# The PV product of a fused decoder layer is issued right behind the scores of its step

### What is the reference?

```python
scores = jnp.einsum('bhqd,bhkd->bhqk', q * scale, k * scale)
weights = jax.nn.softmax(scores.astype(jnp.float32), axis=-1).astype(scores.dtype)
out = jnp.einsum('bhqk,bhkd->bhqd', weights, v)
out = out.transpose(0, 2, 1, 3).reshape(b, s, HEADS * DIM_HEAD)
return out @ Wo
...
x = _layernorm(x + _L0_attn_ref(x, ...), axis=-1)
x = _layernorm(x + _L0_xattn_ref(ctx_2048, x, L0_xattn_b, itok_Bx1_68_817), axis=-1)
x = _layernorm(x + _L0_ffn_ref(x, ...), axis=-1)
```

### What was edited?

The block of eight lines that issues PV for unit n - 3 moves up in TensorE's program, from behind the transposes and the cross-attention's pieces to the place right behind the scores of unit n. Its waits go with it; the lists of the other engines stay as they are.

```diff
@@ -1171,6 +1171,18 @@
                     pe.wait_ge(s["tl_done"], 2 * stage + 2)
                     t_of = lambda T: T[:, stage % TS, half, :, :].rearrange("d h k -> d (h k)")
                     split_mm(bank[S_BANK[n % 2]][:, :], XTh[:, c], XTl[:, c], t_of(Th), t_of(Tl)).then_inc(s["s_full"], 1)
+                k = n - PV_LAG
+                if 0 <= k < NU:
+                    grp, u, half = unit(k)
+                    pe.wait_ge(s["pt_done"], k + 1)
+                    pe.wait_ge(s["v_done"], k + 1)
+                    if u == 0 and half == 0 and grp:
+                        pe.wait_ge(s["y_added"], grp)
+                    for j in range(HU):
+                        ins = mm(bank[ACC][:, half * D:(half + 1) * D], PTs[:, k % 3, j * P:(j + 1) * P],
+                                 VP[:, k % 3, j * D:(j + 1) * D], start=u == 0 and half == 0 and j == 0,
+                                 stop=u == UB - 1 and j == HU - 1, skip_group_check=True)
+                    ins.then_inc(s["pv_full"], 1)
                 if 0 <= f < NF:
                     expert_in(f, 0)
                 xs = scores(n)
@@ -1224,18 +1236,6 @@
                         ins.then_inc(s["px_full"], 1)
-                k = n - PV_LAG
-                if 0 <= k < NU:
-                    grp, u, half = unit(k)
-                    pe.wait_ge(s["pt_done"], k + 1)
...
-                    ins.then_inc(s["pv_full"], 1)
                 for x in xs[1:]:
                     cross_scores(x)
```

### Where does the old version spend its time?

How to read it: one execution, slowest core, us unless ns; L and a number is a source line. 1 busy time by engine, 2 the same in 40 slices (tenths; PEclk the granted TensorE clock), 3 DMA queues, 4 the chain that set the end, 5 groups by cost and what they waited for, 6 DMA issues and landing times.

```text
span 288.3 us, 6304 instructions
## 1 busy us (share of the span) xinstructions
PE 251.7 (87%) x2146; PEld 227.8 (79%) x2146; DVE 206.0 (71%) x518; ACT 173.6 (60%) x547; POOL 134.2 (47%) x202
## 2 busy tenths in 40 slices
PE   8878989996998999999798896699969999799791
PEld 7656779985887878888587785599959998799691
DVE  5865856777676886677775678848897769876862
ACT  2457676775784768877588655257635775344351
POOL 4113643524381247632758533576626545552432
PEclk9999999999999999999999999579995999999996
DMA  5990015255157002300305003400000000000000
GB/s 166 232 260 2 12 29 158 82 122 156 49 140 245 0 3 84 87 0 2 84 15 155 2 5 88 144 21 2 2 3 2 22 2 0 20 1 2 10 10 18
DMA packets 24999, 17.58 MB, mean 61 GB/s; under 512 B 4286, under 2 KB 24008, under 8 KB 24392
## 3 DMA queue, kind: packets, MB, share of 16 engines
q1 hardware_dynamic: 23352, 16.66, 22.1%
q10 hardware_dynamic: 1616, 0.53, 0.9%
HBM read 11.69 MB, written 5.25 MB: 59 GB/s over the span
## 4 chain that ended last, share of the span: by engine, by line
PE 44%; DVE 23%; ACT 10%; issue 7%; DMA 7%; POOL 6%; SPq 1%; ACTq 1%; POOLq 0%; DVEq 0%
PE bank L1251 8%; PE bank L1032 8%; PE bank L1034 7%; PE bank L1033 7%; ACT EX L638 5%; PE bank L1235 5%; PE bank L1038 3%; DVE PTs L924 2%; DVE SG L866 2%; DMA WQ<-in_L_attn_Wq 2%; DMA QP<-q_rows 2%; PE bank L1208 2%; PE bank L1120 2%; DVE NMX L847 2%; POOL EX L488 1%
## 5 line engine op out<-in xcount | busy, mean ns | idle before, releaser
L488 POOL TENSOR_TENSOR EX<-EX,RCP 128x512 f32<-128x512 f32 x32 | 33.5, 1048 | 74.7 <-DVE RCP L972 74.6
L638 ACT ACTIVATE EX<-bank,NMX 128x128 f32<-128x128 f32 x128 | 45.1, 368 | 12.3 <-DVE NMX L847 12.1
L1251 PE MATMUL bank<-WD,HT 128*128 128x128 f32 x256 | 37.5, 292 | 3.6 <-ACT WY L631 3.1
L596 ACT ACTIVATE Th<-bank 128x512 fp32r<-128x512 f32 x32 | 19.1, 598 | 31.3 <-PE bank L1034 31.0
L1251 PEld LDWEIGHTS bank<-WD,HT 128*128 128x128 f32 x256 | 33.5, 204 | 4.2 <-issue 3.5
L618 ACT ACTIVATE SG<-bank 128x512 f32<-128x512 f32 x32 | 19.2, 599 | 27.2 <-PE bank L1034 27.1
L1235 PE MATMUL bank<-VP,PTs 128*128 128x128 f32 x256 | 34.6, 278 | 0.0
L866 DVE SCALAR_TENSOR_TENSOR SG<-SG,bank 128x512 f32<-128x512 f32 x32 | 21.8, 682 | 17.0 <-ACT SG L618 17.0
L497 POOL TENSOR_TENSOR Z<-WY,Z 128x256 f32<-128x256 f32 x28 | 20.5, 732 | 26.8 <-ACT WY L631 26.6
L1235 PEld LDWEIGHTS bank<-VP,PTs 128*128 128x128 f32 x256 | 31.1, 192 | 0.0
L631 ACT ACTIVATE WY<-bank,WT 128x128 f32<-128x128 f32 x64 | 19.9, 367 | 15.8 <-DVE WT L832 14.2
(11 more groups left out here) (177 smaller groups left out, 761.2 us busy)
## 6 DMA issues: line engine op xcount, KB each, us to landing
k_rows<-KT SPq DMA_DIRECT2D x12, 192.0 KB, 2.6
KP<-k_rows SPq DMA_DIRECT2D x4, 576.0 KB
q_rows<-QT SPq DMA_DIRECT2D x12, 192.0 KB, 2.4
QP<-q_rows SPq DMA_DIRECT2D x4, 576.0 KB
GUD<-in_L_ffn_gate_w SPq DMA_DIRECT2D x4, 256.0 KB, 5.5
GUD<-in_L_ffn_up_w SPq DMA_DIRECT2D x4, 256.0 KB, 4.5
GUD<-in_L_ffn_down_w SPq DMA_DIRECT2D x4, 256.0 KB, 4.6
WV<-in_L_attn_Wv SPq DMA_DIRECT2D x1, 512.0 KB, 10.7
```

Of the source, the lines that this page charges most:

```text
L488: g.tensor_tensor(e, e, RCP[:, n % 4, :, None].broadcast_to([P, HU, P]), ALU.mult).then_inc(s["p_norm"], 1)
L638: ins = a.activation(EX[:, n % 3, j * P:(j + 1) * P], bank[S_BANK[n % 2]][:, j * P:(j + 1) * P], ACT.Exp, bias=NMX[:, n % 4, j:j + 1], acc ...
L1251: ins = mm(to[:, h2 * D:(h2 + 1) * D], HT[:, f % 2, i, h2 * P:(h2 + 1) * P], WD[:, e, i, :], start=i == 0, stop=i == 1)
```

### How fast was the old version?

| | |
|---|---|
| median of 3 runs | 290.52 us (287.26 to 398.17) |
| the profiled execution's own time | 290.39 us |
| its span | 288.3 us |
| TensorE matmul (PE) | 251.7 us busy, 87% |
| VectorE (DVE) | 206.0 us, 71% |
| ScalarE (ACT) | 173.6 us, 60% |
| GpSimd (POOL) | 134.2 us, 47% |
| mean granted TensorE clock | 0.962 |
| chain that ended last, by engine | PE 44%, DVE 23%, ACT 10%, issue 7%, DMA 7%, POOL 6% |

### What did the forecast say?

The prediction took TensorE to bound the attention steps: about 17 us of new waits for VP, less 5 us replacing existing waits, leaves about 12 us more, 302.5 us, with 295.5 to 310 us as the range.

### Faster or slower?

Run time went up by 9.3%.

The changed kernel takes 315.92 us (314.57 to 318.96, 4 runs) against 290.37 us before (the median with a fourth run added): a ratio of 1.0934, 95% interval 1.0804 to 1.1063. It is slower by 25.6 us. One run before took 398.17 us; the median does not hang on it, and in two later sets of 13 runs the kernel before took 287.78 to 293.62 us. The profiled execution took 315.72 us, its span is 313.9 us at a mean granted clock of 0.966, against 0.962 before.

The account below looks back on a forecast made before the run.

Parts of the forecast that it names:

- TensorE bounds the attention steps, and no work is added: Attention steps: TensorE's matmuls stand nearly without a gap, a quiet step takes about 3.7 us, and the change takes no work away.
- The direction, slower because PV now needs copies made only just before: PV in the attention steps: it needs its copies right behind the next scores; chance 0.84 for slower by over 2%.
- The copy that sets the wait: ScalarE's list in a step: t, exponentials, then VP, which comes too late for PV; TensorE stands still some 0.8 us.
- the prediction's own working, with PV ready at 50.61 us: Quiet step: scores move up to 49.83 us, PV stands ready 0.78 us later at 50.61, VP ends at 51.43.
- the second, later step: Step with more cross-attention work in between: PV ready at 120.66 us, VP at 121.01, 0.35 us later.
- the 17 us forecast for VP alone: Loop PV, t, Th, exponentials, VP, PV: waits add up, about 0.6 us in some 28 steps, 17 us.
- 5 us that replace others: TensorE's existing waits, such as those for QTN: new waits replace part of them, so 5 us is taken off.
- The rival way: VP's lateness falls mostly on steps with other waits or more matmuls behind t: under 6 us, about 294 us; within 2%: 0.12.

### Why was the prediction wrong in size, and in the copy that sets it?

**TensorE bounds the attention steps, and no work is added: right.** Busy times of VectorE and ScalarE are unchanged within 1.0 us, and TensorE's gaps became the kernel's time. The start of the last unit's scores that the timelines list came 28.9 us later (182.41 against 153.53 us), of which 3.3 us were given back by the end.

**The direction, slower because PV now needs copies made only just before: right, and this is the main cause.** PV waited 30.2 us in 27 places, before in none. With PV left in its new place but multiplying the unit one step older, the kernel took 288.52 us (ratio to the kernel before 0.9961, 0.9914 to 1.0008) in place of 315.92. The place is free; the freshness of the operands is what costs. With the fresh unit, but PV moved down behind the t product and the setup products, it took 290.54 us (1.0001, 0.9952 to 1.0051).

**The copy that sets the wait, ScalarE's copy of the values (VP): the step that failed.** The prediction followed ScalarE's list (t, Th, exponentials, VP) to its end and reckoned VP 0.8 us late in a quiet step (one with little other work on TensorE). That was nearly so: 0.9 us in the like step of the changed kernel. It did not follow VectorE's list to the copy of the turned weights (PTs). There, copies that prepare keys and weights for other products (setup copies, such as KR) stand ahead of PTs, and they wait for ScalarE's half of the same setup work (such as KT), which stands behind the exponentials. So PTs is on ScalarE's way too, with one or two copies of 0.34 to 0.7 us added, and came 1.5 us late in that step. The trace of the kernel before had this already, in the same quiet step:

```profile
50.97 0.42 DVE L886 TENSOR_TENSOR KR<-bank,KT 128x256 f32<-128x256 f32 x1 [0.97 <-ACT KT L660]
51.31 0.68 DVE L924 COPY PTs<-bank 128x512 f32<-128x512 f32 x1
```

PTs ended at 51.99 us there, 0.56 us behind VP (51.43), and it ended behind VP in 22 of the 32 units; the prediction's own working, with PV ready at 50.61 us, would have given 1.4 us with it. In the second, later step that the prediction worked out, PTs ended ahead of VP.

In the changed kernel, PTs ended 16 of the waits with 18.2 us, VP only 8 with 6.8 us, and Y, the residual sum at the three changes of sequence pair, 3 with 5.2 us. With PTs put ahead of the setup copies alone the time fell to 308.29 us, and VP then ended the waits in 22 places with 17.4 us. So the 17 us forecast for VP alone were near, in fewer and longer waits; what hid behind PTs was not reckoned.

**The size, 17 us of waits less 5 us that replace others, 12 us in all: both terms too small, and a third one missing.** The wait was 1.1 us in 27 places (30.2 us), not 0.6 in 28. The other waits of TensorE shrank by 11.2 us (30.1 to 18.9), not by 5. The difference of the two, 19.0 us, is still less than the 25.6 us by which the span grew. The like steps show the rest: a step of 3.67 us (46.97 to 50.64 us before) became one of 5.13 (52.78 to 57.91), 1.46 us longer, with 1.20 us listed as wait. PV after a stop needs 0.91 us to the next product where it needed 0.81, and the listed wait begins 0.17 us after the scores have streamed through. About 0.26 us in 27 places is 7 us, an estimate from this one step, which the prediction had no term for. TensorE's listed busy time points the same way: 257.8 us against 251.7 for the same 2146 matmuls, with 3.4 us of the growth at PV (38.0 against 34.6).

**The rival way, waits under 6 us in all and 294 us: it did not come.** The later steps do have shorter waits (0.34 to 0.84 us around 130 to 150 us, away from Y), but the first fifteen are 0.9 us and more each.

**What did not explain it.** That t comes later behind an early PV was a fair rival, since with VP moved ahead of the exponentials and PTs ahead of the setup copies the changed kernel still took 304.79 us. The kernel before with those two moves alone took 298.75 us, so most of that remainder was the price of the moves; and PV in the early place with the older unit, 288.52 us, leaves the rival nothing. The clock is not the cause of the total: the mean granted clock was 0.966 after and 0.962 before. Within the run it shifted: 0.98 against 1.00 in the attention steps (30 to 196 us after, 30 to 171 us before) and 0.94 against 0.91 behind them. By these shares some 3 us went in the first part and came back in the second, an estimate; the 3.3 us given back by the end may be these.

### What carries over to other kernels?

An instruction that waits for several engines must be followed up every one of their lists, to the point where its operand is made, past everything that stands ahead of it there; the list that looks shorter can itself wait for the longer one. Here the trace of the kernel before already showed which copy ended last. In a software pipeline a consumer that moves ahead in its step can need operands that are a step older: here one more step of lag, with the same three buffers, took 27 us back. To start a producer earlier by reordering its engine can cost more than it brings: putting VP ahead of the exponentials, and nothing else, took the changed kernel from 315.92 to 355.66 us.

### What did the runs show of the hardware that was not expected?

In this kernel a stop of TensorE cost more than the stop. Eight PV matmuls took 0.81 us from their start to the next product when they followed without a gap and 0.91 us after a wait of 1.2 us, at full granted clock in both cases. They also took 0.91 us where, with both copies moved ahead, PV started only 0.25 us late.

Around some of the longer stops the clock fell too, and not around all. In the changed kernel the granted clock was 1.00 from 37 to 77 and from 84 to 196 us, with waits of 0.3 to 1.7 us ahead of most PVs. It was 0.50, the lower of its two levels (1.2 and 2.4 GHz), from 30 to 32 and from 78 to 80 us, at the two longest waits, 2.28 and 1.89 us. With VP ahead of the exponentials the clock was 1.00 from 40 to 64 us with waits of 2.50 to 2.77 us, and it fell right after the next one, of 2.76 us; between 68 and 140 us, with waits of mostly 1.9 to 3.3 us, it was 0.86 on average, and matmuls that took 0.28 us took 0.41 us where it was low.
